# Fused tail of a four-layer block: transposes, gating, roots and combinations placed at other steps of the tile loop

**Profiler page.** How to read it: one execution, slowest core, us unless ns; L and a number is a source line. 1 busy time by engine, 2 the same in 40 slices (tenths; PEclk the granted TensorE clock), 3 DMA queues, 4 the chain that set the end, 5 groups by cost and what they waited for, 6 DMA issues and landing times. The chain is left out here.

```text
span 2145.4 us, 27108 instructions
## 1 busy us (share of the span) xinstructions
PE 1639.1 (76%) x8419; PEld 929.2 (43%) x8442; DVE 1722.0 (80%) x2275; ACT 1205.2 (56%) x1863; POOL 1332.6 (62%) x646
## 2 busy tenths in 40 slices
PE   4465765766664568888888889999999999157788
PEld 1121322222224435666556655666555666023344
DVE  2999999999977645998599947888658888578876
ACT  5776766675643116666666626555465555146576
POOL 2578888788983001998089924888518888663221
PEclk7787988889995569999999999999999999579999
DMA  7537546446546122332322242434444632542200
GB/s 260 196 129 232 178 145 220 165 150 202 177 137 256 69 81 69 110 97 71 106 79 84 72 168 100 167 128 177 152 162 154 213 109 70 178 138 63 74 21 30
DMA packets 121399, 289.21 MB, mean 135 GB/s; under 512 B 22801, under 2 KB 32273, under 8 KB 117073
## 3 DMA queue, kind: packets, MB, share of 16 engines
q1 hardware_dynamic: 86800, 206.73, 28.2%
q0 software_dynamic: 11520, 37.76, 6.0%
q10 hardware_dynamic: 22944, 43.00, 5.4%
HBM read 198.97 MB, written 88.47 MB: 134 GB/s over the span
## 5 line engine op out<-in xcount | busy, mean ns | idle before, releaser
L491 POOL TENSOR_TENSOR ssm_hs<-ssm_hs,ssm_Cs 128x1024 f32<-128x1024 f32 x128 | 313.8, 2461 | 89.3 <-DVE ssm_hs L458 89.3
L491 POOL TENSOR_TENSOR moe_hs<-moe_hs,moe_Cs 128x1024 f32<-128x1024 f32 x128 | 301.6, 2356 | 56.5 <-DVE moe_hs L458 55.6
L458 DVE TENSOR_TENSOR_SCAN moe_hs<-moe_dA,moe_bu 128x1024 f32<-128x1024 f32 x128 | 292.6, 2286 | 22.7 <-ACT moe_dA L372 14.6
L481 POOL TENSOR_TENSOR moe_U<-moe_U,moe_hs 128x1024 f32<-128x1024 f32 x128 | 302.0, 2360 | 6.3
L1445 PE MATMUL moe_pgu<-all_Wreg,moe_xt 128*128 x1920 | 305.1, 313 | 0.0
L458 DVE TENSOR_TENSOR_SCAN ssm_hs<-ssm_dA,ssm_bu 128x1024 f32<-128x1024 f32 x128 | 291.7, 2279 | 0.1
L304 PE MATMUL ssm_pY<-ssm_hs,ssm_ident 128*128 128x512 f32 x512 | 273.0, 661 | 8.6 <-POOL ssm_hs L491 8.5
L1395 PE MATMUL moe_pgu<-all_Wreg 128*128 128x256 f16 x2112 | 252.4, 277 | 3.1 <-DVE moe_hsl L1647 2.8
L1395 PEld LDWEIGHTS moe_pgu<-all_Wreg 128*128 128x128 f16 x2112 | 209.9, 100 | 54.6 <-issue 11.6
L1445 PEld LDWEIGHTS moe_pgu<-all_Wreg,moe_xt 128*128 128x128 f16 x1920 | 188.0, 98 | 96.2 <-issue 2.3
L743 POOL TENSOR_TENSOR ssm_wlo<-ssm_wst,ssm_whi 128x1360 f16<-128x1360 f32 (+2 forms) x63 | 189.2, 3003 | 44.8 <-ACT ssm_wst L678 44.8
(11 more groups left out here) (274 smaller groups left out, 3298.8 us busy)
## 6 DMA issues: line engine op xcount, KB each, us to landing
ssm_wst<-in_w_all SPq DMA_DIRECT2D x51, 680.0 KB, 4.9
y_d<-moe_yo ACTq DMA_DIRECT2D x80, 256.0 KB
all_Wreg<-w_hi SPq DMA_DIRECT2D x16, 1088.0 KB
all_Wreg<-w_lo SPq DMA_DIRECT2D x16, 1088.0 KB
w_hi<-ssm_whi SPq DMA_DIRECT2D x51, 340.0 KB, 2.3
w_lo<-ssm_wlo SPq DMA_DIRECT2D x51, 340.0 KB, 3.1
ssm_Cs<-c_d SPq DMA_DIRECT2D x64, 256.0 KB, 5.3
all_Wreg<-w_sh SPq DMA_DIRECT2D x11, 768.0 KB, 9.0
```

What stands on the lines that cost most here:

```text
L458: self.nc.vector.tensor_tensor_scan(self.hs[:, j, :, :].rearrange("p k t -> p (k t)"), self.dA[:, q, :, :].rearrange("p k t -> p (k t)"), ...
L481: self.nc.gpsimd.tensor_tensor(Y, Y, self.hs[:, j, :, :], ALU.add).then_inc(self.acc_done, 1)
L491: self.nc.gpsimd.tensor_tensor(self.hs[:, j, :, :], self.hs[:, j, :, :], self.Cs[:, i:i + 1, :].to_broadcast([P, HC, L]), ALU.mult)\
```

**Starting point.**

| what | value |
|---|---|
| time, median of 3 runs | 2147.91 us (2143.99 to 2150.92) |
| the profiled execution's own time | 2147.24 us |
| its span in the trace | 2145.4 us |
| PE busy over the span | 1639.1 us (76%) |
| DVE busy | 1722.0 us (80%) |
| ACT busy | 1205.2 us (56%) |
| POOL busy | 1332.6 us (62%) |
| tail's tile loop, first matmul to the last | from 1886 us to 2143 us |
| granted clock of TensorE, mean of the run | 0.901 |

**Task.**

```python
def _qlinear(x, w):                       # _L1_ffn_ref
    wq, ws = _quant_weight(w)             # weights rounded to -1, 0, 1
    xq, xs = _quant_act(x)                # rows scaled by max|x| / 127, rounded
    y = jnp.einsum('bsi,oi->bso', xq, wq)
    return y * xs * ws
gate = jax.nn.silu(_qlinear(x, w_gate))
up = _qlinear(x, w_up)
return _qlinear(gate * up, w_down)
...
x = x + _L0_xattn_ref(ctx_1024, _layernorm(x, axis=-1), ...)
x = x + _L0_ffn_ref(_layernorm(x, axis=-1), ...)          # top 4 of 16 experts, and a shared one
x = x + _L1_xattn_ref(ctx_1024, _layernorm(x, axis=-1), ...)   # ends with y * silu(z), z the normed x
x = x + _L1_ffn_ref(_layernorm(x, axis=-1), ...)
```

**Change tried.** In each of the first three batches, for the next batch: all four products `y_gate`, the transposes and the sums `gated` are bound to steps of two tiles (silu and products at the second tile of the batch, transposes and sums one in each step of the third); before, they were spread over the steps `(1,2)`, `(1,3)`, `(2,0)`, `(2,1)`. Both square roots come at the ends of tiles, ahead of the rounding; the norms on VectorE follow the clips of `hq`. `x_scale(i + 2)` comes after the clips and no longer ahead of them, in every tile. `x_transpose(i + 1)` and `x_evac(i + 1)` come after step 2 and no longer after step 3. The combinations of tiles 9 to 15 lie in other tiles, and fewer rows are fetched ahead of the loop.

```diff
@@ -1806,20 +1806,10 @@
         o_out = m.sem("o_out")
 
 
-        COMBINED = {0: (6, 7), 1: (8,), 2: (9,), 3: (10, 11), 4: (12,), 5: (13,), 6: (14,), 7: (15,)}
-        FETCHED = {0: (9,), 1: (10, 11), 2: (12,), 3: (13,), 4: (14,), 5: (15,)}
-
-        GATED = {(1, 2): 0, (1, 3): 1, (2, 0): 2, (2, 1): 3}
-
-        def gate_at(b, t, f):
-
-            first = (1, 0) if b == 0 else (0, 2)
-            if b + 1 < B and t == first[0] and 0 <= f - first[1] < 2:
-                return [(b + 1) * KC + 2 * (f - first[1]) + j for j in range(2)]
-            return []
-
-        def root_at(b, t, f):
-            return b + 1 < B and (t, f) == ((0, 3) if b == 0 else (0, 1))
+        COMBINED = {0: (6, 7), 1: (8,), 3: (9, 10), 4: (11,), 5: (12,), 7: (13,), 8: (14, 15)}
+        FETCHED = {0: (7, 8, 9), 1: (10, 11), 2: (12,), 4: (13, 14), 5: (15,)}
+
+        SILU, GATED = 1, 2
 
 
         ybank = [py] + [p[:].rearrange("p (k t) -> p k t", k=KC) for p in (pg[0], pg[1], pu[0])]
@@ -1881,15 +1871,15 @@
                     fetch(i)
                 for i in range(KC):
                     y_gate(i)
-                for i in range(KC + 1, 2 * KC + 1):
+                for i in range(KC + 1, KC + 3):
                     fetch(i)
                 for i in range(TT):
                     b, t = divmod(i, KC)
                     if i + 1 < TT:
                         x_clip(i + 1)
-                    for f in range(FC):
-                        for j in gate_at(b, t, f):
-                            y_gate(j)
+                    if t == SILU and b + 1 < B:
+                        for j in range(KC):
+                            y_gate((b + 1) * KC + j)
                     for j in FETCHED.get(i, ()):
                         fetch(j)
 
@@ -1995,20 +1985,14 @@
                             weighted(tiles[q // TOPK], q % TOPK)
                             if q % TOPK == TOPK - 1:
                                 combined(tiles[q // TOPK])
-                        if root_at(b, t, f):
-                            norm(0, b + 1, c_sd, c_rs, c_ln)
-                        if b + 1 < B and (t, f) in GATED:
-                            gated((b + 1) * KC + GATED[t, f])
-                        if b + 1 < B and (t, f) == (2, 2):
-                            norm(1, b + 1, a_sd, a_rs, a_ln)
+                        if b + 1 < B and t == GATED:
+                            gated((b + 1) * KC + f)
                     s = sh[:, i, :]
                     dve.wait_ge(mx_rdy, (i + 1) * FC)
                     own(V.reduce_max(s[:, 0:1], hm[:, i % 2, :], AX.X))
                     own(V.tensor_scalar(s[:, 1:2], s[:, 0:1], 1.0 / 127.0, EPS, ALU.mult, ALU.add))
                     V.tensor_scalar(s[:, 3:4], s[:, 1:2], wsc[:, 2:3], None, ALU.mult)
                     V.reciprocal(s[:, 2:3], s[:, 1:2]).then_inc(s_rdy, 1)
-                    if i + 2 < TT:
-                        x_scale(i + 2)
                     if i >= 2:
                         dve.wait_ge(th_rdy, 2 * (i - 1))
                     for a in range(2):
@@ -2016,6 +2000,12 @@
                         dve.wait_ge(rnd_rdy, 2 * i + a + 1)
                         V.tensor_scalar(hq[:, i % 2, half], gg[:, i % 2, half], -ROUND, 127.0, ALU.add,
                                         ALU.min).then_inc(hq_rdy, 1)
+                    if b + 1 < B and t == 0:
+                        norm(0, b + 1, c_sd, c_rs, c_ln)
+                    if b + 1 < B and t == GATED:
+                        norm(1, b + 1, a_sd, a_rs, a_ln)
+                    if i + 2 < TT:
+                        x_scale(i + 2)
                     if i:
                         add(i - 1)
                 add(TT - 1)
@@ -2075,8 +2065,6 @@
                     b, t = divmod(i, KC)
                     for f in range(FC):
                         g = i * FC + f
-                        if b + 1 < B and (t, f) == (2, 2):
-                            root(1, b + 1, a_mv, a_sd)
                         act.wait_ge(gu_rdy, g + 1)
                         if i >= 2:
                             act.wait_ge(hq_rdy, 2 * (i - 1))
@@ -2086,18 +2074,23 @@
                             x_round(i + 1)
                         if i and f in (1, 2):
                             h_evac(i - 1, f - 1)
-                        if root_at(b, t, f):
-                            root(0, b + 1, c_mv, c_sd)
-                        for j in gate_at(b, t, f):
-                            gate_of(j)
-                        if f == 3 and i + 2 < TT:
+                        if f == 2 and i + 1 < TT:
+                            x_evac(i + 1)
+                        if b + 1 < B and t == SILU and f < 2:
+                            for j in range(2):
+                                gate_of((b + 1) * KC + 2 * f + j)
+                        if f == 3 and i + 2 < TT and t != GATED:
                             layernorm(i + 2)
-                    if i + 1 < TT:
-                        x_evac(i + 1)
+                    if b + 1 < B and t == 0:
+                        root(0, b + 1, c_mv, c_sd)
+                    if b + 1 < B and t == GATED:
+                        root(1, b + 1, a_mv, a_sd)
                     act.wait_ge(s_rdy, i + 1)
                     for a in range(2):
                         half = gg[:, i % 2, a * IF // 2:(a + 1) * IF // 2]
                         nc.scalar.activation(half, half, ACT.Identity, bias=rnd[:], scale=sh[:, i, 2:3]).then_inc(rnd_rdy, 1)
+                    if i + 2 < TT and t == GATED:
+                        layernorm(i + 2)
                 for a in range(2):
                     h_evac(TT - 1, a)
 
@@ -2164,10 +2157,10 @@
                         mm.then_inc(gu_rdy, 1)
                         if i and f in (1, 2):
                             h_transpose(i - 1, f - 1)
-                        if b + 1 < B and (t, f) in GATED:
-                            y_transpose((b + 1) * KC + GATED[t, f])
-                    if i + 1 < TT:
-                        x_transpose(i + 1)
+                        if f == 2 and i + 1 < TT:
+                            x_transpose(i + 1)
+                        if b + 1 < B and t == GATED:
+                            y_transpose((b + 1) * KC + f)
                     if i:
                         down(i - 1)
                 for a in range(2):
```

**Predicted.** VectorE was taken to bound the loop's tiles while later batches' work remains, TensorE the last four. The sum was 14 - 6 - 7 - 3 = -2 us, so 2146 us, range 2134 to 2158 us.

**Outcome.** The edit cost 0.53% of the run time.

| | before | after |
|---|---|---|
| median of 14 runs each | 2148.38 us (2143.61 to 2153.74) | 2161.39 us (2154.69 to 2166.17) |
| ratio, 95% interval | | 1.0053 (1.0038 to 1.0067) |
| span of the profiled execution | 2145.4 us | 2161.9 us |
| DVE busy over the span | 1722.0 us | 1724.2 us |
| PE busy over the span | 1639.1 us | 1643.2 us |

The kernel became slower by 0.53%, 11.4 us on 2148.38 us by the ratio (8.2 to 14.4); the two medians lie 13.0 us apart, the two traces 16.5 us. The work is the same, so the time lies in waits and in matmuls that ran at a lower clock behind them, and in the loop of the 16 tiles, whose first silu starts at 1889.43 us before and 1889.90 us after.

A forecast was written before the change was run, and what follows sets the result against it.

The forecast's parts named there:

- 14 us lost by the scale: Next tokens' scale, 1.3 us, lies bare on VectorE behind the clips: 14 us more over 11 tiles that VectorE bounds.
- the 16 us of gains: Tile loop: the forecast's three gains together, 6 us tokens' transpose and fetches, 7 us bank and products, 3 us roots.
- the reading that the last tiles would hardly move: Last four tiles: TensorE bounds them, busy 57.44 of 61 us, so little moves there.
- The 6 us from late fetches and an early token transpose: Of TensorE's 11.7 us waiting for evacuated tokens, 6 us won by earlier transpose and fewer fetches before the first clip.
- The 7 us from one transpose in each step: TensorE's waits at the one bank (11.2 us) and for GpSimd's product (3.5 us): about half, 7 us, won.
- the 3 us from roots at tiles' ends: Roots at tiles' ends load their table while ScalarE waits for VectorE anyway: an estimated 3 us won.
- The strongest way to the other side: Single bank chains each gated tile's steps; bank waits stay, 14 us bare, 6 us won: 2156 us.

**Why the prediction was wrong.**

The prediction was 2146 us, 2134 to 2158 us; the kernel took 2161.39 us, 11.4 us more than the kernel before by the ratio, where 2 us less was forecast. The forecast rested on 14 us lost by the scale, against 6, 7 and 3 us won. The main cause of the slower time is the scale that moved behind the clips. The steps that failed are the 16 us of gains, of which nothing was left on balance, and the reading that the last tiles would hardly move.

**The main cause was seen, and counted in too few tiles.** In each tile the maximum and scale of the next tokens, 1.3 us on VectorE, moved from ahead of the clips, where VectorE waits for ScalarE's rounding anyway, to behind them. With this one move made alone, the kernel before took 2168.48 us, 0.96% more; with the scale put back ahead in eleven of its fourteen tiles, the changed kernel took 2150.79 us in place of 2161.39. The forecast was 14 us over 11 tiles; alone the move cost 18.5 us in the loop and 20.7 us between medians. Of the 18.5 us, 3.6 lie in the three last tiles that have a scale ahead of them, for which the forecast had nothing; the other 14.9 us are close to it.

**The step that little would move in the last four tiles failed.** TensorE is busy 57.44 of 61 us there, and the forecast read this as slack for VectorE. But the tile is a closed chain through both engines: TensorE may be two steps ahead, VectorE's `gg` frees its banks, and the clips and the addition stand between the steps of one tile and the next. VectorE's longer end of the tile made TensorE wait 1.30 us in each, and three of the four tiles grew from 11.5 to 12.9 us, 4.3 us in all, of which 3.6 go when the scale is put back ahead; the fourth has no scale behind the tile ahead of it, and stayed at 11.5 us.

**The 6 us from late fetches and an early token transpose were not won.** With two tiles fewer fetched ahead of the first clip, tile 0 gained 3.1 us and the loop 2.8 us. With the early token transpose added to that, the loop took 3.8 us more again (by the measured times 1.0012 of before in place of 0.9990, with intervals that overlap), and tile 1 still took 22.8 us, though the wait for the evacuated tokens was gone. Tiles 0 and 1 did go from 41.5 to 32.0 us in the changed kernel, but the larger part came with the gating and the roots: these moved alone, tiles 0 and 1 gained 6.7 us.

**The 7 us from one transpose in each step and the 3 us from roots at tiles' ends were not won on balance.** GpSimd's products are no longer waited for (3.5 us before), but the waits at the one bank stayed at 11.2 us. And a gated tile (the third of a batch, beside which the next batch's sums are made) now ends in root, rounding, clips, norm, normed tokens, scale and addition in one row, as nothing of the next batch can start before the fourth sum. Tiles 3, 7 and 11 went from 43.9 to 55.0 us; with gating and roots alone, and the scale ahead in all other tiles, to 53.3 us. That run took 1.0009 of before (0.9996 to 1.0021), and its loop 2.2 us more: gain and loss cancel. Behind gated tile 10, in the changed kernel with the scale put ahead elsewhere, TensorE waited 3.44 us, and the granted clock was 0.50 over the 5.3 us after it.

That fall is the lower of its two levels, 1.2 in place of 2.4 GHz. The Trainium skill, in "TensorE: Matmul & The Clock Gate", section "Part 1: The HAM clock gate (the "warmup" mystery)", says that the clock is gated: 1.2 GHz for an engine that has idled, 2.4 GHz once it is warm. The trace agrees on the two levels: four matmuls take 1.89 us right behind 3.44 us of idleness, and 1.04 us behind 1.15 us of it. The length of one wait alone does not tell which it will be: in the changed kernel four matmuls took 1.04 us behind a wait of 3.03 us.

The 3 us of the roots stood on no row. Their own table load does hide: in the changed kernel it stands ahead of ScalarE's wait, and the rounding starts 0.25 us after the root. The load back to silu does not: behind gated tile 10 it stands between the normed tokens and the silu that `gg` needs, from 2076.74 to 2078.02 us, in the time in which TensorE waits. The Trainium skill, in "ScalarE: Activation LUTs", section "What ACT_TABLE_LOAD costs", puts a load at about 1283 ns and a switch with its drain at about 2.66 us. The trace agrees on the load, 1.28 us each; the silu starts 0.02 us behind it, so a switch takes 1.3 us here and not 2.66. What the roots' place costs apart from the gating's was not separated.

**The strongest way to the other side** named 2156 us: the bank's waits stay, 14 us are lost and 6 us won. It had the waits at the bank right, 11.2 us before and after. The 6 us were not won, and it did not have the waits behind the gated tiles and in the last tiles.

With the scale put back ahead, the rest of the change stands at 1.0015 of before (0.9999 to 1.0031), 1.7 us more in the loop: that, and not the 16 us of gains in the sum, is what it brings. The parts made alone come to 3.2 us in the loops (2.8 won by the fetches, 3.8 lost by the transpose, 2.2 lost by gating and roots). The other placing of the combinations was not run alone, so how it shares in the difference of 1.5 us is open.

**What to carry to other kernels.**

Work that fills one engine's wait for another costs nothing there, and nearly its whole length a few instructions later (1.2 of 1.3 us a plain tile here): before a call is moved, look at what ended the idle time on either side of it. An engine with idle time is not free to take more when another waits for what it frees: VectorE was busy only 28.00 of 34.53 us in the plain tiles, TensorE 34.28, and yet VectorE's moved call lengthened each. Read the closed chain of one turn of the loop, not the busiest engine. Gathering the work for the next batch beside one tile takes its waits out of the tiles ahead, but makes one long row at that tile's end, which the next tile pays for. And when a wait seems to have shrunk, add up what the profile books under other releasers at the same instruction.

**What the runs showed of the hardware.**

TensorE's granted clock fell after a wait of 3.44 us, and 5.3 us ran at 0.50; after a wait of 1.15 us it did not fall. The wait that the new order made was thus paid for beyond its own length, in matmuls 0.42 us apart (four from 2079.63 to 2081.31 us) in place of 0.22 us. One wait's length alone does not decide it. In the changed kernel a wait of 3.03 us (ending at 1984.53 us) was followed by four matmuls in 1.04 us; in the kernel before a wait of 1.76 us (ending at 1972.45 us), 0.6 us of transposes behind another of 2.54 us, was followed by four in 1.89 us.

A table load on ScalarE took 1.28 us in these traces, and where the next function had nothing else to wait for it started 0.01 to 0.02 us behind the load.
